# Two last layers of a decoder stack: cross-attention and MLP of one batch placed among the self-attention steps of the other

**Trace summary.** One profiled execution on the slowest core, in us unless ns is written; L12 is line 12 of the kernel. 1 busy time (PEld: TensorE's weight loads), 2 busy tenths in 40 slices (PEclk: granted clock), 3 DMA queues, 4 the chain that ended last, 5 costly groups with the idle time before them and its releaser, 6 DMA issues.

```text
span 1068.3 us, 13856 instructions
## 1 busy us (share of the span) xinstructions
PE 925.0 (87%) x5276; PEld 559.6 (52%) x5276; DVE 665.8 (62%) x1204; ACT 464.8 (44%) x629; POOL 372.9 (35%) x264
## 2 busy tenths in 40 slices
PE   5999977778758999999999887689999999998877
PEld 2555643445434455554545686444555544457854
DVE  6777765664762766666555695446666665556953
ACT  5454553445423444444544343134444444443431
POOL 2242210000001565555344432005665544544420
PEclk9899998899877999999999898889999999998989
DMA  5000001003002000000000050000000000000000
GB/s 212 13 19 20 14 7 33 1 9 113 0 1 69 1 1 1 1 1 1 1 1 1 1 149 0 1 1 1 1 1 2 1 1 1 1 1 1 1 1 20
DMA packets 14301, 18.73 MB, mean 18 GB/s; under 512 B 1851, under 2 KB 11164, under 8 KB 14108
## 3 DMA queue, kind: packets, MB, share of 16 engines
q1 hardware_dynamic: 14236, 17.85, 5.5%
HBM read 14.58 MB, written 0.52 MB: 14 GB/s over the span
## 4 chain that ended last, share of the span: by engine, by line
PE 65%; DVE 23%; ACT 5%; issue 5%; POOL 1%; DVEq 0%; POOLq 0%; ACTq 0%
PE st L1013 11%; PE oacc L1029 11%; PE work L970 5%; PE work L987 4%; DVE mneg L1719 3%; PE work L977 3%; PE oacc L1050 3%; PE work L1291 3%; DVE mneg L1664 2%; PE oacc L1268 2%; PE work L1301 2%; PE oacc L1280 2%; DVE peak L1598 2%; PE work L1134 1%; PE work L1240 1%
## 5 line engine op out<-in xcount | busy, mean ns | idle before, releaser
L1719 DVE TENSOR_REDUCE mneg<-work 128x2 f32<-128x1024 f32 x128 | 156.0, 1222 | 99.2 <-PE work L987 98.9
L1395 ACT ACTIVATE probs<-st 128x1024 f32<-128x1024 f32 x128 | 131.1, 1024 | 104.2 <-PE st L1013 104.2
L894 POOL TENSOR_TENSOR psum<-psum,probs 128x1024 f32<-128x1024 f32 x64 | 151.2, 2363 | 67.5 <-ACT probs L1395 64.2
L894 POOL TENSOR_TENSOR psum<-probs 128x1024 f32<-128x1024 f32 x32 | 76.1, 2379 | 202.1 <-ACT probs L1395 202.1
L1029 PE MATMUL oacc<-probs,v 128*64 128x512 f32 x512 | 139.4, 623 | 0.0
L905 POOL TENSOR_TENSOR x_res<-x_res,rows 128x512 f32<-128x512 f32 x20 | 25.8, 1290 | 190.5 <-DVE z L1560 184.2
L1715 DVE TENSOR_TENSOR lo<-work,hi 128x1024 fp32r<-128x1024 f32 x32 | 39.2, 1224 | 72.6 <-ACT hi L1464 72.4
L1664 DVE TENSOR_REDUCE mneg<-work 128x8 f32<-128x616 f32 (+4 forms) x55 | 51.0, 942 | 35.6 <-PE work L1204 21.7
L987 PE MATMUL work<-hi 64*128 64x512 f32 x256 | 64.8, 502 | 6.4 <-DVE lo L1715 4.7
L970 PE MATMUL work<-hT,wa 128*128 128x512 f32 x128 | 64.2, 624 | 1.2 <-DVE rden L1589 0.9
L1453 ACT ACTIVATE probs<-work 77x1024 f32<-77x1024 f32 (+3 forms) x50 | 46.1, 928 | 42.6 <-PE work L1240 42.5
(11 more groups left out here) (226 smaller groups left out, 1917.0 us busy)
## 6 DMA issues: line engine op xcount, KB each, us to landing
kp<-k SPq DMA_DIRECT2D x32, 64.0 KB, 2.0
wa<-wts_in SPq DMA_DIRECT2D x2, 832.0 KB, 6.3
wb<-wts_in SPq DMA_DIRECT2D x1, 1344.0 KB, 11.6
rows<-rows_in SPq DMA_DIRECT2D x1, 896.0 KB, 6.6
w_l3m<-wts_in SPq DMA_DIRECT2D x1, 768.0 KB, 4.3
w_l2m<-wts_in SPq DMA_DIRECT2D x1, 768.0 KB, 4.1
ks<-k SPq DMA_DIRECT2D x32, 19.5 KB, 1.8
x_res<-x_in SPq DMA_DIRECT2D x2, 256.0 KB, 4.1
```

Source lines behind the costliest of these rows:

```text
L894: pool.tensor_tensor(total, one, probs2[:, u], ALU.add).then_inc(pair_added, 1)
L1395: act.activation(probs2[:, u], st[:, :, :], ACT.Exp, scale=HB ** -0.5).then_inc(st2_taken, 1)
L1719: dve.tensor_reduce(mneg[:, u, 0:HB + 1:HB], w[:, :, :], AX.X, ALU.max, negate=True).then_inc(work_free[it.slot], 1)
```

**Old kernel.**

| what | value |
|---|---|
| time, median of 3 (range) | 1063.84 us (1063.29 to 1067.12) |
| profiled execution / its span | 1070.0 us / 1068.3 us |
| mean granted TensorE clock | 0.94 |
| TensorE busy | 925.0 us, 87% of the span |
| VectorE, ScalarE, GpSimd busy | 665.8, 464.8, 372.9 us |
| chain that ended last, by engine | PE 65%, DVE 23%, ACT 5%, issue 5% |
| layer 2, cross-attention and MLP | about 592 to 717 us |
| layer 3, the same, to the end | about 965 to 1068 us |

**Task.**

```python
B, S, D = (2, 512, 128)          # sizes of the input that is run
CTX_LEN, CTX_DIM = (77, 96)
H, DH = (16, 64)
def _attn(xq, xkv, wq, wk, wv, wo, bo):
    q = (xq @ wq).reshape(b, sq, H, DH)
    k = (xkv @ wk).reshape(b, sk, H, DH)
    v = (xkv @ wv).reshape(b, sk, H, DH)
    score = jnp.einsum('bqhd,bkhd->bhqk', q, k) * DH ** (-0.5)
    w = jax.nn.softmax(score, axis=-1)
    o = jnp.einsum('bhqk,bkhd->bqhd', w, v).reshape(b, sq, INNER)
    return o @ wo + bo
def _block(x, context, ...):
    x = _attn(_layernorm(x, ln1), _layernorm(x, ln1), a1...) + x
    x = _attn(_layernorm(x, ln2), context, a2...) + x
    h = _layernorm(x, ln3) @ ff_w1 + ff_b1
    u, gate = jnp.split(h, 2, axis=-1)
    x = u * jax.nn.gelu(gate, approximate=False) @ ff_w2 + ff_b2 + x
    return x
```

**Change tried.** The job list of the last two layers is one run of 32 self-attention steps, in which a step's preparation of later pairs crosses the layer's border. Each step has eight places (points). The rest of a layer for one batch (`chain`: norm, eight units, norm, MLP, next layer's norm) is spread over points of later steps: (layer 2, batch 0) from step 9 of layer 2, (layer 2, batch 1) from step 1 of layer 3, (layer 3, batch 0) from step 9 of layer 3. (Layer 3, batch 1) comes behind the last step, on its own. KV, G and U move to other steps. PT and CO go through the rotating `work` buffers instead of `st` and the second accumulator, and each CO does a tile of 128 queries whose result VectorE adds to the residual. The weights are loaded in parts, and both MLPs' weights share one home. A third buffer joins the rotation behind the last self-attention step.

```diff
-SLOTTED = ("LNT", "AK", "AQ", "AV", "AM", "AT", "AX", "QK", "V", "M", "T", "DEN", "KV", "G", "U", "S", "F", "OUT")
+SLOTTED = ("LNT", "AK", "AQ", "AV", "AM", "AT", "AX", "QK", "V", "M", "T", "DEN", "KV", "G", "U", "S", "PT", "CO", "F", "OUT")
 
 QUAD_FIRST = (0, 16, 20)
+POINTS = 8
...
     def self_step(layer, s, beside):
-        nxt = s + 1 < STEPS
+
+        def later(n):
+            n += pair_no(layer, s)
+            return (LAYERS[0] + n // STEPS, n % STEPS) if n < len(LAYERS) * STEPS else None
+
+        nxt, ahead, last, older = later(1), later(2), None, None
+        if pair_no(layer, s) >= 1:
+            last = later(-1)
+        if pair_no(layer, s) >= 2:
+            older = later(-2)
 
         def extra(place):
             for job in beside.get(place, ()):
                 put(*job)
 
         put("SC", layer, s, 0)
-        if s >= 2:
-            put("O", layer, s - 2)
-        if s:
-            put("TAKE", layer, s - 1)
-        extra("start")
         if nxt:
-            put("LO", layer, s + 1)
-            put("M", layer, s + 1, 0)
-        extra("gap0")
+            put("LO", *nxt)
+        extra(0)
+        if older:
+            put("O", *older)
+        if last:
+            put("TAKE", *last)
+        if nxt:
+            put("M", *nxt, 0)
+        extra(1)
         put("SC", layer, s, 1)
+        extra(2)
         put("PV", layer, s, 0)
         if nxt:
-            put("M", layer, s + 1, 1)
-        extra("gap1")
-        if s:
-            put("DSUM", layer, s - 1)
+            put("M", *nxt, 1)
+        extra(3)
+        if last:
+            put("DSUM", *last)
         put("SC", layer, s, 2)
+        extra(4)
         put("PV", layer, s, 1)
         if nxt:
-            put("V", layer, s + 1)
-            put("M", layer, s + 1, 2)
-        extra("gap2")
+            put("V", *nxt)
+            put("M", *nxt, 2)
+        extra(5)
         put("SC", layer, s, 3)
-        if s:
-            put("DEN", layer, s - 1)
+        extra(6)
+        if last:
+            put("DEN", *last)
         put("PV", layer, s, 2)
         if nxt:
-            put("M", layer, s + 1, 3)
-        if s + 2 < STEPS:
-            put("QK", layer, s + 2)
+            put("M", *nxt, 3)
+        extra(7)
+        if ahead:
+            put("QK", *ahead)
         if nxt:
-            put("T", layer, s + 1)
-        if s + 2 < STEPS:
-            put("HI", layer, s + 2)
-        if s:
-            put("ON", layer, s - 1)
+            put("T", *nxt)
+        if ahead:
+            put("HI", *ahead)
+        if last:
+            put("ON", *last)
         put("PV", layer, s, 3)
 
-    def cross_step(layer, k):
-        if k < UNITS:
-            put("S", layer, k)
-        if 0 <= k - 1 < UNITS:
-            put("SM", layer, k - 1)
-        if 0 <= k - 3 < UNITS:
-            put("PT", layer, k - 3)
-        if k < UNITS:
-            put("SE", layer, k)
-        if 0 <= k - 4 < UNITS:
-            put("CO", layer, k - 4)
+    def chain(layer, b):
+
+        jobs_at = []
+
+        def at(point, *job):
+            jobs_at.append((point, job))
+
+        def norm_at(point, layer, n):
+            at(point, "LS", layer, n, b)
+            at(point + 1, "LR", layer, n, b)
+            at(point + 2, "LZ", layer, n, b)
+            at(point + 4, "LNT", layer, n, b)
+
+        at(0, "XA", layer, b)
+        norm_at(0, layer, 2)
+        for j in range(2 * QT):
+            k = 2 * QT * b + j
+            at(6 + 2 * j, "S", layer, k)
+            at(7 + 2 * j, "SE", layer, k)
+            at(8 + 2 * j, "SM", layer, k)
+            at(10 + 2 * j, "PT", layer, k)
+            if j % 2:
+                at(12 + 2 * j, "CO", layer, k // 2)
+        end = 12 + 2 * (2 * QT - 1)
+        norm_at(end, layer, 3)
+        for f in range(FT):
+            at(end + 5 + 2 * f, "F", layer, f, b)
+        at(end + 13, "OUT", layer, b)
+        if layer + 1 in LAYERS:
+            norm_at(end + 13, layer + 1, 1)
+        order = {"CO": 0, "PT": 1, "SE": 2, "SM": 3, "S": 4}
+        return sorted(jobs_at, key=lambda e: (e[0], order.get(e[1][0], -1 if e[1][0] == "OUT" else 5)))
...
+    points = {}
+
+    def place(layer, s, point, *job):
+        n = pair_no(layer, s) * POINTS + point
+        points.setdefault(divmod(n, POINTS), []).append(job)
+
+    place(2, 0, 3, "LS", 2, 1, 1)
+    place(2, 1, 0, "LR", 2, 1, 1)
+    place(2, 1, 5, "LZ", 2, 1, 1)
+    place(2, 3, 5, "LNT", 2, 1, 1)
+    for p in range(PAIRS):
+        place(2, 1 + p, 1, "KV", 2, p)
+        place(2, 1 + p, 5, "G", 2, p)
+        place(3, 4 + p // 2, p % 2 * 4, "KV", 3, p)
+        place(3, 4 + p // 2, p % 2 * 4 + 2, "G", 3, p)
+    for b in range(B):
+        place(2, 7, 3 + 4 * b, "U", 2, b, 0)
+        place(2, 9, 2 + 4 * b, "U", 2, b, 1)
+        for half in range(2):
+            place(3, 8, 1 + 4 * b + 2 * half, "U", 3, b, half)
     for layer in LAYERS:
...
-        for s in range(STEPS):
-            if s == PAIRS + 1:
-                beside = {"gap0": [("XA", layer, 0)], "gap2": [("LS", layer, 2, 0)]}
-            if 10 <= s < 14:
-                p = 2 * s - 20
-                beside = {"gap0": [("KV", layer, p)], "gap1": [("G", layer, p), ("KV", layer, p + 1)],
-                          "gap2": [("G", layer, p + 1)]}
...
-        for k in range(UNITS + 4):
-            if k == UNITS:
-                put("F", layer, 0, 0)
-            cross_step(layer, k)
-            if k == 0:
-                put("TAKE", layer, STEPS - 1)
-            if k == 1:
-                put("O", layer, STEPS - 2)
-                put("DSUM", layer, STEPS - 1)
...
-            if k == 12:
-                put("XA", layer, 2)
-                put("LS", layer, 3, 0)
-            if k == 13:
-                put("LR", layer, 3, 0)
-                put("LZ", layer, 3, 0)
-            if k == UNITS - 1:
-                put("LNT", layer, 3, 0)
-            if k == UNITS + 1:
-                put("F", layer, 1, 0)
-        put("XA", layer, 3)
-        put("F", layer, 2, 0)
-        put("LS", layer, 3, 1)
-        put("F", layer, 3, 0)
-        put("LR", layer, 3, 1)
-        put("LZ", layer, 3, 1)
-        put("OUT", layer, 0)
-        put("LNT", layer, 3, 1)
-        more = layer + 1 in LAYERS
-        put("F", layer, 0, 1)
...
+        for b in range(B):
+            if (layer, b) != (LAYERS[-1], B - 1):
+                for point, job in chain(layer, b):
+                    place(layer, (b + 1) * PAIRS + 1, 1 + point, *job)
+    for n in range(len(LAYERS) * STEPS):
+        self_step(LAYERS[0] + n // STEPS, n % STEPS, {i: points.pop((n, i), ()) for i in range(POINTS)})
+    layer, s = LAYERS[-1], STEPS - 1
+    rest = [job for key in sorted(points) for job in points[key]]
+    put("TAKE", layer, s)
+    put("O", layer, s - 1)
+    put("DSUM", layer, s)
+    put("DEN", layer, s)
+    put("ON", layer, s)
+    for job in rest:
+        put(*job)
+    put("O", layer, s)
+    for point, job in chain(layer, B - 1):
+        put(*job)
     return jobs
...
+            elif what == "PV" and (layer, job[2], job[3]) == (LAYERS[-1], STEPS - 1, QT - 1):
+                slots = 3
...
-        vbz = at("vbz", [P, 2, B, 2 * CH * P])
-        w_l3m = at("w_l3m", [P, 3 * F])
+        vbz = at("vbz", [P, PAIRS, B, 2 * P])
         mrow2 = at("mrow2", [P, 2, T], F32R)
+        act_at = place[0]
+        act2 = at("act2", [P, FT, T])
+        gbuf2 = at("gbuf2", [P, 2, T])
...
-            def load_self(layer):
-                wq, wk, wv, wo = big_in["l%dsa" % layer]
-                if layer > LAYERS[0]:
+            def load_self(layer, part):
+                src = big_in["l%dsa" % layer][part]
+                if layer > LAYERS[0] and part < 3:
+                    sp.wait_ge(work_full, deep.item("V" if part == 2 else "QK", layer - 1, STEPS - 1).full())
+                elif layer > LAYERS[0]:
                     sp.wait_ge(out_full, deep.count("XA", layer - 1, 1))
+                elif part == 0:
+                    sp.wait_ge(projected, quad_no(1, QSTEPS - 1) + 1)
+                if part < 3:
+                    sp.dma_start(wa[:, part, :], src).then_inc(wa_loaded[part], 16)
...
-                if i == 0:
-                    sp.wait_ge(work_full, deep.item("OUT", 0, 1).full())
+                sp.wait_ge(work_full, deep.item("OUT", 2 * i, 1).full())
                 at_ = WTS[LATE[i] + "1"]
-                sp.dma_start(w_late[LAYERS[i]][:], wts_in[:, at_:at_ + 3 * F]).then_inc(late_loaded[i], 16)
...
-            def turn_probs(layer, k):
+            def turn_probs(it, layer, k):
                 pe.wait_ge(p_done, deep.count("SM", layer, k))
-                pe.wait_ge(st2_taken, deep.st_use["PT", layer, k, 0])
+                w = open_item(it)
                 for c in range(CH):
-                    mm = pe.transpose(st[:, c // 4, (c % 4) * P:(c % 4 + 1) * P], e2[:, k % 4, c * P:(c + 1) * P], ident[:])
-                mm.then_inc(st2_full, 1)
-
-            def weigh_cross(layer, k):
```

(189 more changed lines are left out.)

**Outcome.** The kernel now needs 3.6% more time.

The changed kernel took 1103.74 us (median of 4; 1101.22 to 1105.84) against 1065.48 us of the kernel before: ratio 1.0356, 95% interval 1.0319 to 1.0393. It is slower by 38 us.

The account below looks back on a forecast made before the run. TensorE was taken to bound self-attention steps, VectorE's chain the cross-attention and MLP stretch. Savings of 51 us (layer 2) and 4 (layer 3), against about 20 of stalls, gave net 35: 1029 us, 8 in 10 between 1008 and 1056.

Parts of the forecast that it names:

- layer 2 saves 51 us: Layer 2's cross-attention and MLP stretch: its 125 us become 2 x 33 plus about 8, saving about 51 us.
- layer 3 saves 4: Layer 3's end: 103 us become 33 for batch 0 plus about 66 for batch 1 alone, saving 4 us.
- new stalls: Loaded self-attention steps: some 16 of them at 1.2 us more each, costing about 20 us.
- 33 us foreseen: TensorE's work for one batch's half stretch at full clock: units, gate products, down projection, transposes, about 33 us.
- The clock: Moved work beside self-attention steps: TensorE's costs were counted at the full clock, about 2.5 us per unit.
- The end for one batch: Batch 1's tail in layer 3: a dependent chain of two norms, eight units at 2.5 us, MLP, store, about 66 us.
- The way to the other side: Two shared PSUM buffers: TensorE waits 1.1 us at some 80 items, about 90 us, ending near 1098; chance slower 0.11.

**Why the prediction was wrong.**

The forecast was 1029 us, 35 faster, from a sum: layer 2 saves 51 us, layer 3 saves 4, new stalls cost 20. The kernel came out at 1103.7, 38 slower.

**Main cause.** Self-attention steps have no room on TensorE: a pure step, with nothing else in it, is 14.33 us with TensorE busy for 14.33 us at the full clock. What is put into such a step finds no idle time to hide in, and here it brought delays of VectorE along. A half stretch (the cross-attention and MLP of one batch) cost 57 us in the six steps at the end of layer 3. In the stretch of its own it had cost about 59: from the first exponential of layer 2's last step at 582.5 us to that of layer 3's first at 715.4 us are 132.9 us; less one pure step, 118.6 for two halves. The steps of both layers show the sum (stretch, its length, TensorE's busy time and the other engines', granted clock), the kernel after first, then the kernel before, whose middle line is layer 2's own stretch:

```profile
341.21:1011.15 669.94, 611.42 (x3519) 351.44 (x3519) 417.63 (x638) 309.61 (x414) 297.57 (x156) 0.96 0.03 10
```
```profile
342.03:582.53 240.50, 229.19 (x1323) 120.16 (x1323) 152.34 (x191) 111.44 (x154) 126.22 (x61) 0.99 0.02 5
582.53:715.42 132.89, 106.06 (x606) 82.67 (x606) 77.90 (x187) 44.16 (x60) 34.14 (x25) 0.86 0.10 30
715.42:954.15 238.73, 227.44 (x1323) 119.69 (x1323) 152.34 (x191) 111.42 (x154) 126.24 (x61) 0.99 0.00 1
```

From the first step of layer 2 to the last of layer 3 are 669.9 us with three halves inside, and 612.1 - 118.6 = 493.5 us with none. The three cost 176.4 us, so the two of layer 2 cost 119.0 where they had cost 118.6: of the 51 us foreseen for layer 2 nothing came (some 6 us of the 119 are folding for layer 3 that had stood at the end). In layer 3 the half of batch 0 cost 57 us in the steps and the end shrank by 23: 34 us lost where 4 were to be saved. That is the whole loss, 34 us between the two profiled executions. With the half of batch 0 of layer 3 alone put back behind the last step the kernel took 1073.9 us, 30 us less than the changed kernel. The other 9 us against the kernel before can't be placed: in the profiled executions these two kernels have spans of 1068.4 and 1068.3 us.

**The step that failed: the new stalls.** The forecast took 1.2 us in each of 16 loaded steps (steps with such work in them), 20 us in all, from steps that carried only key and value products. TensorE's work was sized well for a half (33 us foreseen, about 34 measured at the end of layer 3), but idle time and lost clock added 14.6 + 8.7 us in those six steps. Over all steps of both layers TensorE was idle for 58.5 us (669.94 less 611.42) and lost 25.6 by 51.2 us at the lower clock; in the kernel before the steps had 22.6 us of idle time and 4.9 lost. The new stalls are about 57 us, not 20. The trace shows how they come about: VectorE takes its work in order, a norm puts some twenty small dependent operations in front of the reductions that hand the two rotating buffers back, and TensorE, in order too, stands. Seven times between 489 and 1011 us it stood for more than 2 us at a stretch, 2.5 to 4.3, and each time VectorE was at one of the eight norms inside the steps. With the statistics and the reciprocal root of those norms left out the kernel took 1065.6 us, 38 us less; with the nine Newton operations of the root alone left out, 1080.1 us, 24 us less.

**The clock.** The forecast let the moved work run at the full clock throughout. At each of the seven standstills, once within it and otherwise 0.3 to 1.7 us behind it, the granted clock fell from 2.4 GHz to the lower of its levels, 1.2 GHz, and stayed there for 6.8 us, once 10.2; without the norms' statistics and roots one stretch of 3.4 us was left in the loaded steps. The Trainium skill ("TensorE: Matmul & The Clock Gate", Part 1) states that the lower clock is the default and activity lifts it; the trace agrees, at 0.78 granted in the step with the longest such stretch and 1.00 in the loaded steps without a norm.

**The end for one batch.** It was foreseen at 66 us on a count that begins 11 us behind the first exponential of the last step; by that count it took 91.1 - 11 = 80 us. This is the second term that failed. What is left there is a chain without anything to fill it. The chain of waits of the changed kernel there (start, duration, engine, output, line):

```profile
1013.48 1.03 ACT probs L1396
...
1014.58 2.38 POOL psum L896
...
1017.10 2.39 POOL psum L896
...
1019.62 2.35 POOL psum L896
1021.99 1.26 DVE dt L1591
1023.27 1.23 DVE dsum L1592
...
1058.39 2.48 PE work L1123 x20
...
1065.36 2.48 PE st L1123 x20
```

From the last exponential three sums on GpSimd and two passes of VectorE follow one on another, then more small steps, before the residual can be added at 1029.59. Two units (128 queries, 8 heads each) come every 7.0 us (1058.39 to 1065.36), 3.5 each. Interleaved, in the kernel before, a unit came every 2.5 us, as the reciprocal of its sums shows:

```profile
1002.69 0.20 DVE rsum L1609
...
1005.21 0.20 DVE rsum L1609
```

There batch 0 filled these waits. The arithmetic of layer 3 was against the change even without stalls: 33 us of TensorE's work went into full steps, and the end fell by 23.

Together the two terms are 51 of the 70 us between the forecast and the profiled executions: 37 more of stalls and 14 more at the end. The rest is smaller: TensorE's work for the three halves with their folding was about 120 us (176.4 less the stalls) where 107 were foreseen, and layer 2's stretch that went away was 119 us beyond a pure step, not 125.

**The way to the other side** that the forecast named was the sharing of two buffers, at 1.1 us for each of 80 added items, to end near 1098 us. The time was near that by luck: the 12 scores in front of which TensorE waited for a maximum cost 6.0 us together in the loaded steps, all idle time that was new in the steps came to 36 us instead of 88, and the long waits stood where VectorE was at a norm. Two buffers, with a VectorE that is held up, fit what the trace shows; a run with a third buffer inside the steps was not made.

**Reordering did not help.** With the root's operations spread over three points the kernel took 1118.9 us, 15 more than the changed kernel: the turning of the normed tile by TensorE waited 21.2 us for it, and more of the root's operations stood beside a sum on GpSimd and took long (14 against 8). With that turning one point later the kernel took 1107.6 us, as the wait went to the next buffer that VectorE had to hand back. With two of the three products left out of each cross-attention score inside the steps it took 1095.8 us: 8 us less for 14 us of TensorE's work. That fits steps where TensorE's work and VectorE's hand-backs are close to each other as limits; no run here shows how the two divide in the steps of the MLP.

**What to carry to other kernels.**

Before work is moved beside a stage, look at how much of that stage the engine that does the work is idle: a stage where it is busy for 14.33 of 14.33 us hides nothing, and only the idle time of the place that the work leaves can be won. In the last layer what leaves the end must shorten it by more than it adds elsewhere; two interleaved batches were only 19 us longer there than one (110.3 against 91.1). A chain of small dependent operations is priced by what stands behind it in that engine's order as well as by its own time: here 14 us of them cost 24.

**What the runs showed of the hardware that was not expected.**

In the loaded norms one of the first operations of the root, 128x4 elements, took much longer than its usual 0.17 us. From the timeline of the changed kernel, VectorE and GpSimd:

```profile
621.76 0.16 DVE L1550 TENSOR_SCALAR var_e<-mv 128x4 f32<-128x4 f32 x1
621.95 2.37 DVE L1551 TENSOR_SCALAR seed<-var_e 128x4 int32<-128x4 int32 x1
```
```profile
621.92 2.37 POOL L896 TENSOR_TENSOR psum<-probs 128x1024 f32<-128x1024 f32 x1 [10.73 <-ACT probs L1396]
```

The long operation began with a sum of the exponentials on GpSimd and lasted exactly as long. In each of the eight loaded norms one of the first two operations took 0.57 to 2.38 us, and each of these eight ended within 0.03 us of the end of a GpSimd sum, however far into the sum it had begun. In the run with the later turning a Newton operation took 2.20 us in the same way. None of the root's operations that began during a GpSimd instruction ended before it, in this run, in the kernel before, or where the root was spread over three points. So the place in VectorE's order decides how many meet one: the eight took 10.3 us together in the changed kernel, and 14 took 21.4 us with the root spread. The Trainium skill ("GPSIMD Engine Reference", Specifications) states that GpSimd's SBUF interfaces are shared with VectorE, and that VectorE instructions in a two-port performance mode or with two SBUF inputs contend for them. The common ends agree; which of the long operations ran in such a mode no run here shows, and none took GpSimd's sums away to prove the cause.
